# An audio tower with product-key attention on one core: gathered rows are summed in 39 portions instead of 12, and the next batch item is begun from the buffers it was prepared in

### What does this kernel compute?

```
def _L0_ffn_ref(x, Wq_pk, pk_keys, Wq, keys_table, values_table, Wo):   # 8 heads, 64 keys
    q = (x @ Wq).reshape(b, n, HEADS, DIM) * DIM ** (-0.5)
    kv_scores, indices = _pk(x, Wq_pk, pk_keys)       # top 16 of 64 on two sides, top 16 of the sums, softmax
    k = jnp.einsum('bnhk,bnhkd->bnhd', kv_scores, keys_table[ind])
    v = jnp.einsum('bnhk,bnhkd->bnhd', kv_scores, values_table[ind])
    ...
    attn = jax.nn.softmax(sim, axis=-1)               # causal
    return out @ Wo
```

### What was edited?

Two things are changed, with what they need around them.

The gathered rows: groups of 5 rows (the 13th of a third has 3), 39 `eat` per batch spread over steps 0 to 58 at `u * 56 // 39`, in whichever of banks 5 and 6 is free. Five steps get two of them (7, 28, 33, 35 and 40). A portion is 10 matmuls in the trace's count. Their results are copied by ACT one portion at a time, and GpSimd waits for each group.

The change of batch: `promote` moves to the end of step 1 of the new batch. Steps 0 to 3 of a batch (`AHEAD` = 4) read `u_front` and `rank_front` directly. Exponent 0 and ranks 0 of the next batch stand in step 63, and the last product of a batch in step 0 of the next. SP loads the next `u_front` after exponent 3, the scores of the next batch start at steps 4 and 5 instead of 0 and 1, and the search's slices, now up to 3.55 per step and with the rank slices cut in two, fill steps 7 to 57 instead of 2 to 57.

```diff
-GROUP = 9
-NG = PAIR_ROWS // GROUP
+GROUP = 5
+NG = -(-PAIR_ROWS // GROUP)
+GROUPS = [range(g * GROUP, min((g + 1) * GROUP, PAIR_ROWS)) for g in range(NG)]
...
-SHARE = 3.3
+SHARE = 3.55
...
-MEALS = [range(g, min(g + 2, NG)) for g in range(0, NG, 2)]
-EAT_AT = [u * 5 for u in range(NT * len(MEALS))]
+EAT_AT = [u * 56 // (NT * NG) for u in range(NT * NG)]
+AHEAD = 4
...
+    for u in range(NT * NG):
+        at = EAT_AT[u]
+        while at in bank[0] and at in bank[1]:
+            at += 1
+        slot(0 if at not in bank[0] else 1, at, ("eat", u))
...
             def batch(n, kind):
-                begin(n)
                 for p in range(STEPS):
                     step(p, kind, n)
+                    if p == 1:
+                        promote(n, "prologue" if kind == "first" else "mid")
                     if kind != "last":
                         front(p, kind, n + 1, n * NT + NT)
-                finish(n)
-                if kind != "last":
-                    promote(n + 1, kind)
...
                 if kind != "last":
+                    sp.wait_ge(s_X, n * STEPS + AHEAD)
                     row(n + 1)
...
-                        pool.wait_ge(s_rf, n * (NT * len(MEALS)) + (c * len(MEALS) + g // 2 + 1))
+                        pool.wait_ge(s_rf, n * (NT * NG) + (c * NG + g + 1))
...
+                u = u_front if p < AHEAD else u_dense
...
-                for g in groups:
-                    pe.wait_ge(s_g[g], n * (NT * 16 * GROUP) + (c + 1) * (16 * GROUP))
-                    for t in range(g * GROUP, (g + 1) * GROUP):
-                        at = (t - groups[0] * GROUP) * 8
-                        last = mm(ps[:, 6, at:at + 8], rows[:, t, :], wmat[:, c, t, :])
+                share = 16 * len(GROUPS[g])
+                pe.wait_ge(s_g[g], n * (NT * share) + (c + 1) * share)
+                for i, t in enumerate(GROUPS[g]):
+                    last = mm(ps[:, 5 + which, i * 8:(i + 1) * 8], rows[:, t, :], wmat[:, c, t, :])
                 last.then_inc(s_rf, 1)
...
             def step(p, kind, n):
...
+                following = (n, p + 1) if p + 1 < STEPS else (n + 1, 0)
+                dense = kind != "epilogue" and not (kind == "last" and p + 1 == STEPS)
+                if dense:
+                    if p + 1 == STEPS:
+                        ready(n + 1, kind)
+                    exponent(*following)
+                if p >= 1 and kind != "epilogue":
+                    product(n, p - 1)
+                if p == 0 and kind != "first":
+                    product(n - 1, STEPS - 1)
+                if dense:
+                    ranks(*following)
```

More of the change, by code:

```diff
@@ L734, in attention @@
     assert max(dve_at.values()) < STEPS and max(max(first.values()) for first in units) < STEPS - 1
+    assert all(units[1]["turn", c] >= max(at for first in units for (name, u), at in first.items() if name == "eat" and u // NG == c)
+               for c in range(NT))
     query_order = {h: i for i, h in enumerate(sorted(range(H), key=lambda h: units[0]["query", h]))}
@@ L993, in product @@
                 last.then_inc(s_main, 1)
-            def begin(n):
-                exponent(n, 0)
-                ranks(n, 0)
             def gathered(u, kind, n):
-                c, groups = u // len(MEALS), MEALS[u % len(MEALS)]
-                free(1, kind, n, ("eat", u))
-                if u % len(MEALS) == 0:
+                c, g = u // NG, u % NG
+                which = 0 if ("eat", u) in units[0] else 1
+                free(which, kind, n, ("eat", u))
+                if g == 0:
                     pe.wait_ge(s_fT, n * NT + (c + 1))
-                for g in groups:
-                    pe.wait_ge(s_g[g], n * (NT * 16 * GROUP) + (c + 1) * (16 * GROUP))
-                    for t in range(g * GROUP, (g + 1) * GROUP):
-                        at = (t - groups[0] * GROUP) * 8
-                        last = mm(ps[:, 6, at:at + 8], rows[:, t, :], wmat[:, c, t, :])
+                share = 16 * len(GROUPS[g])
+                pe.wait_ge(s_g[g], n * (NT * share) + (c + 1) * share)
+                for i, t in enumerate(GROUPS[g]):
+                    last = mm(ps[:, 5 + which, i * 8:(i + 1) * 8], rows[:, t, :], wmat[:, c, t, :])
                 last.then_inc(s_rf, 1)
@@ L1062, in weigh, with ready, begin @@
                     last.then_inc(s_o, 1)
-            def begin(n):
-                exponent(n, 0)
-                ranks(n, 0)
-            def step(p, kind, n):
[L1069 to L1075, removed]
+            def ready(b, kind):
+                pe.wait_ge(s_row, b * 16 + 16)
+                pe.wait_ge(s_um, b * NT + NT)
+                pe.wait_ge(s_empty[1], emptied(1, kind, b - 1, ("rank", NT - 1)))
+            def begin(b, kind):
+                ready(b, kind)
+                exponent(b, 0)
+                ranks(b, 0)
+            def step(p, kind, n):
+                following = (n, p + 1) if p + 1 < STEPS else (n + 1, 0)
[10 more added lines that the diff above has]
+                    ranks(*following)
                 for name, i in here(0, p, kind) + here(1, p, kind):
@@ L1088, in step @@
                     weigh(m, kind, n)
-            def finish(n):
-                product(n, STEPS - 1)
-            run(pe, front, nothing, begin, step, finish)
+            run(pe, front, nothing, begin, step)
         @block.scalar
@@ L1139, in exponentials @@
                 act.wait_ge(s_X, n * STEPS + (p + 1))
-                if p >= 2:
+                if not (isinstance(n, int) and n == 0 and p < 2):
                     act.wait_ge(s_w, n * STEPS + (p - 1))
@@ L1148, in gathered @@
             def gathered(u, n):
[L1149 to L1152, removed]
+                c, g = u // NG, u % NG
+                which = 0 if ("eat", u) in units[0] else 1
+                act.wait_ge(s_rf, n * (NT * NG) + (u + NG + 1))
+                t0, t1 = GROUPS[g][0], GROUPS[g][-1] + 1
+                src = ps[:, 5 + which, 0:(t1 - t0) * 8].rearrange("p (t s h) -> p s h t", s=2, h=GH)
                 skip = 1 if t0 == 0 else 0
@@ L1205, in step @@
                 if p == STEPS - 2:
-                    act.wait_ge(s_empty[1], emptied(1, kind, n, ("eat", NT * len(MEALS) - 1)))
+                    for which in range(2):
+                        meals = [key for key in units[which] if key[0] == "eat"]
+                        act.wait_ge(s_empty[which], emptied(which, kind, n, max(meals, key=lambda key: units[which][key])))
                     nc.scalar.copy(kvT[:, 0:GH, :], kvg[:]).then_inc(s_kg, 1)
-            run(act, front, promote, nothing, step, nothing)
+            run(act, front, promote, nothing, step)
         @block.vector
@@ L1449, in step @@
                     mask(m, kind, n)
-            run(dve, front, nothing, nothing, step, nothing)
+            run(dve, front, nothing, nothing, step)
 def kernel(**inputs):
```

38 lines of the change are left out of this document (19 added, 19 removed).

### What does the profiler show before the change?

One profiled execution on the slowest core, in us unless ns is written; L12 is line 12 of the kernel. 1 busy time (PEld: TensorE's weight loads), 2 busy tenths in 40 slices (PEclk: granted clock), 3 DMA queues, 4 the chain that ended last, 5 costly groups with the idle time before them and its releaser, 6 DMA issues.

```text
span 6906.7 us, 100555 instructions
## 1 busy us (share of the span) xinstructions
PE 6309.4 (91%) x28770; PEld 4150.4 (60%) x28770; DVE 4232.3 (61%) x17211; ACT 2083.1 (30%) x4972; POOL 3145.8 (46%) x3045
## 2 busy tenths in 40 slices
PE   4677776299999999999999999999999999999999
PEld 2477773156666666666666666666666666666666
DVE  6655554885757565757575756575757575656521
ACT  2322222123323233323232323232323232333323
POOL 0000001475655555556565555564646464656550
PEclk7555557598888888878898888888888888888887
DMA  1000002132222222222232222222222222222230
GB/s 34 0 0 0 0 0 71 28 89 80 76 75 75 73 72 75 78 69 77 73 80 72 78 72 75 74 76 71 78 72 76 73 78 72 75 74 75 76 81 11
DMA packets 176708, 428.99 MB, mean 62 GB/s; under 512 B 72864, under 2 KB 76960, under 8 KB 175584
## 3 DMA queue, kind: packets, MB, share of 16 engines
q1 hardware_dynamic: 79312, 223.50, 11.7%
q0 software_dynamic: 96912, 199.72, 11.0%
HBM read 415.54 MB, written 9.06 MB: 61 GB/s over the span
## 4 chain that ended last, share of the span: by engine, by line
PE 73%; DVE 7%; issue 1%; ACT 1%; DMA 0%; DVEq 0%; SPq 0%; ACTq 0%; POOLq 0%
PE ps L926 73%; DVE eq L1369 1%; DVE eq L1365 1%; DVE w L1426 1%; DVE eq L1371 1%; ACT ex L1142 0%; DVE topi L1242 0%; ACT L1142 0%; ACT L1127 0%; DVE top L1236 0%; DMA half<-halves_dram 0%; DVE sc L1248 0%; DVE hot L1393 0%; DVE hot L1398 0%; DVE idxf L1402 0%
## 5 line engine op out<-in xcount | busy, mean ns | idle before, releaser
L918 POOL DMA_INDIRECT rows<-table_dram,idxT x3024 | 3110.2, 1029 | 2433.8 <-PE ps L926 1485.5
L1426 DVE SCALAR_TENSOR_TENSOR w<-ps,ex 128x750 f32<-128x750 f32 x1024 | 958.5, 936 | 1988.2 <-PE ps L926 1848.3
L926 PE MATMUL ps<-u_dense,ktab 68*128 68x375 f32 x4096 | 1747.2, 555 | 53.9 <-issue 31.4
L926 PE MATMUL ps<-w,dtab 128*128 128x375 f32 x4096 | 1701.3, 543 | 0.0
L1142 ACT ACTIVATE ex<-ps 128x750 f32<-128x750 f32 x1024 | 815.8, 797 | 1512.7 <-PE ps L926 1512.1
L926 PEld LDWEIGHTS ps<-w,dtab 128*128 128x128 f32 x4096 | 887.8, 217 | 636.1 <-issue 216.6
L926 PEld LDWEIGHTS ps<-u_dense,ktab 68*128 68x128 f32 x4096 | 793.3, 214 | 524.3 <-issue 275.9
L926 PEld LDWEIGHTS ps<-wmat,rows 128*128 128x128 f32 x6048 | 834.2, 223 | 37.4 <-issue 26.5
L926 PE MATMUL ps<-wmat,rows 128*128 128x8 f32 x6048 | 837.7, 279 | 0.0
L926 PE MATMUL ps<-rank_dense,half 128*128 128x375 bf16 x2048 | 549.8, 353 | 20.2 <-DVE w L1426 19.4
L926 PEld LDWEIGHTS ps<-rank_dense,half 128*128 128x128 bf16 x2048 | 213.3, 106 | 468.7 <-issue 321.5
(11 more groups left out here) (190 smaller groups left out, 7207.0 us busy)
## 6 DMA issues: line engine op xcount, KB each, us to landing
dtab<-dense_dram SPq DMA_DIRECT2D x256, 512.0 KB
ktab<-key_sums SPq DMA_DIRECT2D x256, 272.0 KB
rows<-table_dram,idxT POOLq DMA_INDIRECT x3024
key_sums<-sums SPq DMA_DIRECT2D x4, 1024.0 KB, 6.7
xin<-x_dram SPq DMA_DIRECT2D x16, 187.5 KB
rows_in<-hh SPq DMA_DIRECT2D x16, 93.8 KB, 2.2
rows_in<-uu SPq DMA_DIRECT2D x16, 93.8 KB, 2.2
u_front<-rows_in SPq DMA_DIRECT2D x16, 93.8 KB, 7.2
```

The source lines that it names most:

```text
L918: nc.gpsimd.indirect_dma_start(out=rows[:, t, :], out_offset=None, in_=table[:, :], in_offset=bass.IndirectOffsetOnAxis(ap=idxT[:, c, t:t ...
L926: return nc.tensor.matmul(out_, lhsT, rhs, start=start, stop=stop)
L1426: nc.vector.scalar_tensor_tensor(w[:, p % 2, :, :], ps[:, 2:4, 0:T], float(K), ex[:, p % 2, :, :], ALU.is_gt, ALU.mult).then_inc(s_w, 1)
```

### What were the times without the change?

| | |
|---|---|
| median of 3 runs | 6909.31 us (6895.31 to 6917.77) |
| profiled execution, its own time | 6908.29 us |
| its span, first to last instruction | 6906.7 us |
| mean granted TensorE clock over the span | 0.797 |
| busy: PE, DVE, POOL, ACT | 91%, 61%, 46%, 30% of the span |

### Did it help?

Change in run time: -7.2%.

The changed kernel takes 6403.03 us, the median of 4 runs (6390.29 to 6409.37); the kernel before, run beside it, 6902.31 us. The ratio is 0.9282, with a 95% interval from 0.924 to 0.9325. The forecast was 6350 us in a range from 6180 to 6540. The profiled execution took 6408.23 us, 500.1 less than that of the kernel before, where the sum had said 562.

What follows compares the result with a forecast made beforehand. It took TensorE to be the bound, its clock lowered by long narrow-matmul rows. Terms of -35.7 us per loop batch, -500 over 14, with -30 and -32 for first and last, gave 6908.3 - 562 = 6346, taken as 6350 (6180 to 6540).

Steps and rivals of the forecast that it cites:

- What bounds the kernel: TensorE, busy 91% of the span at a mean clock of 0.85, which long rows of narrow matmuls pull down.
- Clock, -38.4 us: TensorE per loop batch: short portions cut time at the lower clock from 103 to 26 us, half of it gained.
- the 26: Us per loop batch left at the lower clock: 12 after five double portions, 11 after single ones, 3 at change of batch.
- Change of batch, -1.2: TensorE between batches: exponent 1 begins earlier, at the back branch's end, saving 1.2 us per loop batch.
- VectorE +2.5: Search slices packed more densely into the steps make VectorE late, costing 2.5 us per loop batch.
- portions +1.4: 27 more entries and exits of `eat` on TensorE, at 0.05 us each, cost 1.4 us per loop batch.
- Sum: All terms: -35.7 us per loop batch, -500 for 14, with first batch -30 and last -32: 562 us less.
- Gathers, loads, GpSimd: GpSimd's row gathers and the `u_front` load were to arrive in time; both put at 0.
- Only pauses lower the clock: Rival: portions bring nothing, only the change of batch gains, -5 us per batch, 6825 us; chance 0.03.
- Portions pull it down too: Rival: short portions also lower TensorE's clock, 60 us low per batch, 6617 us; chance 0.13.
- Clock up throughout: Rival: TensorE's clock never falls, -48.6 us per loop batch, 6144 us, say 6145; chance 0.17.
- VectorE and GpSimd: Two rivals: VectorE sets the pace, 12 us per batch, 6490 us, chance 0.10; GpSimd's queue slows it, 7320, chance 0.02.

Runs made afterwards that it cites:

- wide_before: The kernel before with its 12 long `eat`, each pass streaming 112 columns instead of 8: 6213.94 us, ratio 0.898.
- eat_inside: The changed kernel with each portion placed between `product` and `ranks` instead of behind `ranks` among small matmuls: 6200.15 us, ratio 0.8968.
- wide_after: The changed kernel with each matmul of an `eat` streaming 112 columns instead of 8: 6105.96 us, ratio 0.8828.
- change_only: The changed kernel with the groups of 9 and the 12 long `eat` of the kernel before: 6870.16 us, ratio 0.9936.
- portions_wide: The kernel before with 39 portions, all streaming 112 columns, and the old change of batch: 6293.21 us, ratio 0.9109.
- portions_only: The kernel before with the 39 portions alone, change of batch and slices as before: 6705.09 us (6543.51 to 6763.68), ratio 0.9722.
- wide_unrolled: `wide_after` with two batches per turn of the loop, so 7 back branches instead of 14: 6093.82 us, ratio 0.8813.

### Why was the prediction right, and where it was off?

**What bounds the kernel.** Right. `wide_before` shows it in the purest form: 346.4 - 301.6 = 44.8 us per batch hung on the clock in long narrow rows; (100.4 - 8.0) / 2 = 46.2 was to be expected by the prediction's reckoning of half.

**Clock, -38.4 us.** This is the step that failed, by its size: the low time that portions of 10 passes leave. It is 41.4 us, not 26, so the clock brought (100.4 - 41.4) / 2 = -29.5 (1.2 us of the difference come from one batch with 103 us low, taken for a mean of 100.4). All three parts of the 26 were too small. Four double portions have a fall behind them in nearly every batch and make 17.3 us, where 12 stood for five (the fifth, at step 40, has none). The single ones make some 18 us instead of 11 (the three parts are counted over 13 batches, 42.0 us together), and not as a faint effect of all 29: behind five of them (those of steps 14, 18, 46, 47 and 51) the clock falls in nearly every batch, and each stands beside other small matmuls. The prediction had named these ("with other light units") and priced them too low. The change of batch has 6.6 us, where 3 stood. `eat_inside` shows that neighbourhood counted: the same portions between dense matmuls leave 18.5 us.

**Change of batch, -1.2, VectorE +2.5, portions +1.4.** Together +2.7; measured at the upper clock, 293.95 (`wide_after`, 294.55 - 0.6) against 297.6: -3.65. Subtraction in the narrow kernels, -32.3 + 29.5, gives -2.8. Portions cost nothing (297.4 against 297.6). VectorE's term was nil in the changed kernel: `w` kept PE waiting for 2.6 us in the whole run and in `wide_after`, the fastest case for it, for 3.4. In `change_only` it wasn't: 34.1 us are 2.1 per batch, of the size guessed (the kernel before has 1.2), and the portions took that away. What is left, -3.5, is not the change of batch alone. PE's idle time per loop batch goes from 4.5 us (`wide_before`) to 1.9 (`wide_after`). At the change of batch it goes from 2.6 (2.8 in the kernel before) to 1.9, so 0.7 to 0.9 us, beside the 1.2 predicted. The other 1.9 us are the waits in the middle of a batch, above all those of steps 16 and 51, which the prediction didn't have; the kernels with portions have none there. The branch behaved as predicted: 3.47 us, with 1.85 to 2.35 idle behind it.

**Sum.** -32.3 per loop batch instead of -35.7 is 48 us of the 62 by which the sum missed; first and last batch brought 47 instead of 62 and hold the rest. By their rows they were at the lower clock for some 53 and 35 us, where 22 each had stood. That the loop batch came so near is in part luck: the clock brought 8.9 us less than forecast, and the other terms, at -2.8 instead of +2.7, 5.5 us more. (The lower bound of the range was off as well: by its own terms, -145 and -40, it would be 6165 and not 6180.)

**Gathers, loads, GpSimd.** Right: no wait for either in the changed kernel. The prediction had no word on whether the two halves add up; they don't, and it didn't see that the portions by themselves would lay the `u_front` load bare.

**Rivals.** "Only pauses lower the clock" is refuted, by `wide_before` above all. The table under "Why this matters for your kernels" in the Trainium skill, "TensorE: Matmul & The Clock Gate", asks that TensorE not be left idle between bursts; no pause was taken out of `wide_before`, and 702 us went. The page's rule isn't empty here, though: `portions_wide` shows 14.7 us low behind a pause and a wait. Its advice to pad thin matmuls agrees in direction with what widening did, though the page gives waits for DMA as the reason, and the gathered rows' matmuls had none here. "Portions pull it down too" (60 us low, 6617) was the nearer of the two clock rivals; the truth, 41.4, lies between it and the forecast. "Clock up throughout" is what `wide_after` does: 6106 us, where 6145 had been worked out. VectorE and GpSimd didn't set the pace in the changed kernel.

**Open.** Which pattern the clock took in the longer runs of `portions_only`; no profile shows it. What the back branch does for 3.5 us on PE's sequencer while it takes 0.045 on ACT's. The trace of the changed kernel has a strong hint, though no experiment: each of the 13 branches that are taken has one instruction transfer of 16384 bytes on queue q8 in it, which begins 0.9 to 1.5 us after the branch does and ends 1.3 to 1.4 us before it; the last branch, which leaves the loop, takes 0.083 us and has none. For the branch at 4467.03, 3.39 us long, it begins after 1.00 us and takes 0.96. Also open: why falls sit at the same steps in every batch while other portions like them pass; `eat_inside` moved them all at once, so single places weren't tried.

### What carries over to other kernels?

When PE is busy and its granted clock is well under 1, look for matmuls that stream few columns: let them stream more where a pass costs the same (here up to 112 columns), and only where that can't be done break the rows up and put each piece between two dense matmuls. Before a long operation is split, ask what it was hiding: here a load of 7.2 us and a turn that had to wait for the last piece, which showed only when the split was tried by itself. The parts of a change need not add up, so run each alone before crediting it.

### What did the runs show of the hardware?

- At the upper clock a pass of 128 rows by 8 columns in f32 takes 0.107 us and one of 112 columns 0.110 us, so the width was nearly free. The narrow one costs the clock: 100.4 us at the lower level per batch of 346.4, with PE busy, against 8.0 of 301.6.
- A pause of 2.35 us was followed by work at the upper clock (`wide_after`), one of 2.42 by the lower (`wide_unrolled`, at 3397.87), and with narrow portions behind it the clock was low for longer: 6.6 us per batch behind the change in the changed kernel and 1.2 in `wide_after`; in the old order, with the wait for `u_front`, 21.5 in `portions_only` and 14.7 in `portions_wide`.
- The back branch takes 3.47 us (median of 14) on PE's sequencer, and 0.045 us on ACT's. With it PE is idle for 1.85 to 2.8 us at a change of batch, without it (`wide_unrolled`) not at all.
